# Reordering the first two pairs of tiles: B rows, adapter chains, weight pieces, next columns and block sums

## The edit

The same instructions are issued in another order in the first two pairs, on SyncE, GpSimd, ScalarE and VectorE; TensorE's program is not touched. In the first pair the high and low parts of the 24 weight pieces are interleaved with the adapter columns, the B rows and the adapter chains, the last four pieces (20 to 23) go through other buffers, and ScalarE's first activations wait for the last piece in their own buffer and not for all pieces. GpSimd gathers the second pair's columns between the B rows of the first. The load of the first half of the weights' blocks stands ahead of all of the first pair's stores and waits for one piece less. In the second pair the sums of the second half of the blocks come later on VectorE, the third pair's x and adapter columns earlier.

```diff
-        slot_no = [n % 10 for n in range(len(pieces))]
+        slot_no = [n % 10 for n in range(20)] + [3, 4, 5, 2]
 # SyncE
-            for q in range(2):
+            sp.wait_ge(w_done, len(pieces) - 1)
+            load_blocks(0)
+            for q in range(3):
                 for i in range(2):
                     put(p0, q, i, order=HEAD)
-            sp.wait_ge(w_done, len(pieces))
-            load_blocks(0)
-            for i in range(2):
-                put(p0, 2, i, order=HEAD)
             load_xt(p0 + 2)
+            for i in range(2):
+                put(p0 + 1, 0, i)
             sp.wait_ge(wt_done, 4)
             load_blocks(1)
-            for q in range(2):
-                for i in range(2):
-                    put(p0 + 1, q, i)
+            for i in range(2):
+                put(p0 + 1, 1, i)
 # GpSimd
-            for j in HEAD:
+            for n, j in enumerate(HEAD):
+                if n:
+                    load_a(1, n - 1)
                 for i in range(2):
                     load_b(0, i, j)
             for p in range(1, PAIRS):
-                for i in range(2):
-                    load_a(p, i)
+                if p > 1:
+                    for i in range(2):
+                        load_a(p, i)
 # ScalarE, silu
-                    act.wait_ge(w_done, len(pieces))
+                    act.wait_ge(w_done, [n for n in range(len(pieces)) if slot_no[n] == 2 * q + i][-1] + 1)
 # ScalarE, pair_step
+                if second:
+                    for i in range(2):
+                        a_gu(p + 1, i)
                 if more:
                     operands(p + 1, first=second)
-                    for i in range(2):
-                        a_gu(p + 1, i)
+                    if not second:
+                        for i in range(2):
+                            a_gu(p + 1, i)
 # ScalarE, first pair
             weights(0, 8)
-            for i in (1, 0):
-                a_gu(p0, i, first=True)
-            weights(8, 24)
+            a_gu(p0, 1, first=True)
+            weights(8, 12)
+            a_gu(p0, 0, first=True)
+            weights(12, 16)
             for i in range(2):
                 b(p0, i, 1, head=True)
+            weights(16, 18)
             t_t(p0, 1, 0, first=True)
             t_t(p0, 0, 1, first=True)
             for i in range(2):
                 b(p0, i, 0, head=True)
-            for q in range(2):
-                for i in range(2):
-                    silu(p0, q, i, head=True)
+            weights(18, 20)
+            for i in range(2):
+                silu(p0, 0, i, head=True)
+            weights(20, 24)
+            for i in range(2):
+                silu(p0, 1, i, head=True)
 # VectorE, pair_step
                 if second:
                     blocks_sums(0)
-                    blocks_lo(0)
                 gated(p, 0)
                 if second:
-                    blocks_sums(1)
-                    blocks_lo(1)
+                    blocks_lo(0)
+                    xt(p + 1)
                 else:
                     u2(p)
-                if more:
-                    operand_sums(p + 1, first=second)
-                    if second:
-                        xt(p + 1)
+                if more and not second:
+                    operand_sums(p + 1)
...
                 if second:
+                    blocks_sums(1)
                     gated(p, 1)
+                    for i in range(2):
+                        a_gu(p + 1, i)
+                    blocks_lo(1)
+                    operand_sums(p + 1, first=True)
 # VectorE, first pair
             weights(0, 8)
-            for i in (1, 0):
-                a_gu(p0, i)
-            weights(8, 24)
+            a_gu(p0, 1)
+            weights(8, 12)
+            a_gu(p0, 0)
+            weights(12, 16)
             for i in range(2):
                 b(p0, i, 1, head=True)
             t_chain(p0, 1, 0, first=True, head=True)
             t_t(p0, 1, 0)
             t_chain(p0, 0, 1, head=True)
             t_t(p0, 0, 1)
+            weights(16, 18)
             for i in range(2):
                 b(p0, i, 0, head=True)
+            weights(18, 20)
+            for i in range(2):
+                mul(p0, 0, i, head=True)
+            weights(20, 24)
             dve.wait_ge(w_done, len(pieces))
-            for q in range(2):
-                gated(p0, q, head=True)
+            for i in range(2):
+                turn(p0, 0, i, head=True)
+            gated(p0, 1, head=True)
```

More of the change, by code:

```diff
@@ L248, in build @@
         slots += [s_flat[:, 512 * n:512 * (n + 1)] for n in range(2)]
-        slot_no = [n % 10 for n in range(len(pieces))]
+        slot_no = [n % 10 for n in range(20)] + [3, 4, 5, 2]
+        assert len(pieces) == len(slot_no)
         wt_slots = [*(sums[:, n, :] for n in range(3)), s_flat[:, 0:512]]
@@ L388, in _ @@
             load_xt(p0 + 1)
-            for q in range(2):
+            sp.wait_ge(w_done, len(pieces) - 1)
+            load_blocks(0)
+            for q in range(3):
                 for i in range(2):
                     put(p0, q, i, order=HEAD)
-            sp.wait_ge(w_done, len(pieces))
-            load_blocks(0)
+            load_xt(p0 + 2)
             for i in range(2):
-                put(p0, 2, i, order=HEAD)
-            load_xt(p0 + 2)
+                put(p0 + 1, 0, i)
             sp.wait_ge(wt_done, 4)
             load_blocks(1)
-            for q in range(2):
-                for i in range(2):
-                    put(p0 + 1, q, i)
+            for i in range(2):
+                put(p0 + 1, 1, i)
             with sp.Fori(1, (PAIRS - 2) // 2) as loop:
```

## What the kernel has to compute

```python
def lora_add(base, inp, A, B):
    Ab = A[layer_idx][lora_indices]
    Bb = B[layer_idx][lora_indices]
    t = jnp.einsum('bri,bni->bnr', Ab, inp)
    return base + jnp.einsum('bor,bnr->bno', Bb, t) * SCALE
gate = lora_add(jnp.einsum('bnh,fh->bnf', x, W_gate), x, A_gate, B_gate)
up = lora_add(jnp.einsum('bnh,fh->bnf', x, W_up), x, A_up, B_up)
act = jax.nn.silu(gate) * up
down = lora_add(jnp.einsum('bnf,hf->bnh', act, W_down), act, A_down, B_down)
...
x = x + down
x = x + jnp.einsum('bct,bcd->bdt', x, weights[condition])
```

## Baseline

| | |
|---|---|
| time, median of 3 runs | 927.15 us (926.75 to 929.46) |
| the profiled execution | 927.07 us, span 925.0 us |
| TensorE busy | 892.5 us (96%), mean granted clock 0.984 |
| VectorE busy | 648.0 us (70%) |
| GpSimd busy | 446.1 us (48%) |
| ScalarE busy | 370.1 us (40%) |

### Profiler output for the unedited kernel

How to read it: one execution, slowest core, us unless ns; L and a number is a source line. 1 busy time by engine, 2 the same in 40 slices (tenths; PEclk the granted TensorE clock), 3 DMA queues, 4 the chain that set the end, 5 groups by cost and what they waited for, 6 DMA issues and landing times.

```text
span 925.0 us, 15560 instructions
## 1 busy us (share of the span) xinstructions
PE 892.5 (96%) x4968; PEld 805.5 (87%) x4968; DVE 648.0 (70%) x1195; ACT 370.1 (40%) x691; POOL 446.1 (48%) x423
## 2 busy tenths in 40 slices
PE   8799899999999999999999999499999999999996
PEld 7687788888888888888888888499999999999996
DVE  5767878678678678678678677556666666666664
ACT  5535334334334334334334333433443443443441
POOL 4344345345346345345245244356666666666640
PEclk9899999999999999999999999799999999999998
DMA  8564654554654554654554555677677677677661
GB/s 298 172 202 128 205 160 125 177 153 122 185 155 117 178 155 125 185 157 117 173 167 117 181 161 152 182 189 197 187 198 186 187 195 188 187 195 188 187 171 46
DMA packets 112568, 156.21 MB, mean 169 GB/s; under 512 B 28608, under 2 KB 82496, under 8 KB 112544
## 3 DMA queue, kind: packets, MB, share of 16 engines
q1 hardware_dynamic: 88992, 81.98, 30.1%
q0 software_dynamic: 23552, 73.95, 29.0%
HBM read 124.42 MB, written 31.46 MB: 169 GB/s over the span
## 4 chain that ended last, share of the span: by engine, by line
PE 89%; DMA 3%; DVE 3%; POOL 2%; issue 2%; ACT 1%; SPq 0%; DVEq 0%; ACTq 0%; POOLq 0%
PE ps L1267 30%; PE ps L1144 11%; PE ps L1146 11%; PE ps L1145 11%; PE ps L1174 5%; PE ps L1176 5%; PE ps L1175 5%; PE ps L1205 4%; PE ps L1206 4%; POOL raw L487 2%; DMA s_raw<-in_w_down 1%; DMA raw<-in_b_all,row 1%; PE ps L1290 1%; PE ps L1278 1%; PE ps L1292 1%
## 5 line engine op out<-in xcount | busy, mean ns | idle before, releaser
L487 POOL DMA_INDIRECT raw<-in_b_all,row x96 | 107.1, 1115 | 259.7 <-DVE b_gu L807 245.4
L1144 PE MATMUL ps<-wgu_hi,xt_hi 128*128 128x480 f32 (+2 forms) x544 | 204.1, 375 | 5.4 <-DVE wgu_lo L780 5.4
L1146 PE MATMUL ps<-wgu_hi,xt_lo 128*128 128x480 f32 (+2 forms) x544 | 204.0, 375 | 0.0
L1145 PE MATMUL ps<-wgu_lo,xt_hi 128*128 128x480 f32 (+2 forms) x544 | 203.5, 374 | 0.0
L487 POOL DMA_INDIRECT raw<-in_agu_all,row x128 | 138.4, 1081 | 56.2 <-issue 53.5
L487 POOL DMA_INDIRECT raw<-in_ad_all,row x128 | 132.8, 1038 | 44.4 <-issue 39.8
L807 DVE SCALAR_TENSOR_TENSOR b_gu<-raw,of_lo,b_gu 128x1024 fp32r<-128x1024 f32 (+2 forms) x96 | 109.7, 1170 | 54.4 <-ACT b_gu L557 54.4
L557 ACT ACTIVATE b_gu<-raw 128x1024 fp32r<-128x1024 f32 (+2 forms) x96 | 91.1, 966 | 103.2 <-DMA raw<-in_b_all,row 103.0
L1144 PEld LDWEIGHTS ps<-wgu_hi,xt_hi 128*128 128x128 f32 x544 | 102.5, 188 | 21.2 <-issue 6.2
L1145 PEld LDWEIGHTS ps<-wgu_lo,xt_hi 128*128 128x128 f32 x544 | 102.5, 188 | 15.7
L1146 PEld LDWEIGHTS ps<-wgu_hi,xt_lo 128*128 128x128 f32 x544 | 102.4, 188 | 14.5
(11 more groups left out here) (129 smaller groups left out, 1833.6 us busy)
## 6 DMA issues: line engine op xcount, KB each, us to landing
turned<-blocks SPq DMA_DIRECT2D x64, 256.0 KB
raw<-turned SPq DMA_DIRECT2D x64, 176.0 KB, 4.1
sums<-turned SPq DMA_DIRECT2D x64, 176.0 KB, 4.3
raw<-in_x_cols SPq DMA_DIRECT2D x16, 512.0 KB, 4.9
act_sb<-in_x_rows SPq DMA_DIRECT2D x32, 256.0 KB
out<-act_sb SPq DMA_DIRECT2D x32, 256.0 KB, 2.6
turned<-blocks SPq DMA_DIRECT2D x32, 192.0 KB
sums<-in_w_gu SPq DMA_DIRECT2D x9, 256.0 KB, 4.7
```

The lines of the kernel that those rows point to most:

```text
L487: return nc.gpsimd.indirect_dma_start(to, None, rows, bass.IndirectOffsetOnAxis(at, 0)).then_inc(sem, 16)
L1144: nc.tensor.matmul(ps, x_hi, w_hi, start=(c == 0), stop=False)
L1145: nc.tensor.matmul(ps, x_hi, w_lo, start=False, stop=False)
L1146: last = nc.tensor.matmul(ps, x_lo, w_hi, start=False, stop=(with_a and c == HC - 1))
```

## Expected

The prediction took TensorE, busy 96% of the span, to bound the kernel. Gains of 6.7, 1.1, 3.6 and about 1.3 us sum to 12.7 us, nearly all lasting to the end, giving 914.5 us, range 910 to 920 us.

## Measured

The kernel needs nearly the same time, 0.21% less.

| kernel | median us | runs | lowest to highest us | ratio to the kernel before, 95% interval |
|---|---|---|---|---|
| before | 928.68 | 12 | 925.23 to 930.05 | |
| changed | 926.27 | 12 | 924.75 to 927.87 | 0.9979 (0.9969 to 0.9989) |

The change makes the kernel about 2 us faster: 0.21%, with an interval of 0.11% to 0.31% (2.4 us between the two medians). The forecast was 914.5 us, and its range (910 to 920 us) does not hold the time. The profiled execution of the changed kernel took 925.74 us, with a span of 923.7 us; that of the kernel before took 927.07 us, with 925.0 us.

What follows compares the result with a forecast made beforehand.

Steps and rivals of the forecast that it cites:

- the 12.7 us won at three places: First three pairs: gains of 6.7, 1.1, 3.6 and about 1.3 us, nearly all on TensorE's path, staying until the end.
- The wait ahead of the first pair's adapter products: First pair: B rows split earlier, third slice starts at about 34.0 us, not about a microsecond after 39.7 us: 6.7 us.
- The stops ahead of the second pair's adapter products: Second pair: TensorE's gap before its adapter products goes, 1.1 us.
- The third pair's columns: Third pair: adapter columns, moved ahead of the last block parts, come in time: 3.6 us, plus about 1.3 us of half clock.
- The way the time might have gone up: Late weights and B rows stop TensorE in several places, 10 us more at half clock: about 932 us; chance of slower 0.03.

## Afterwards

### Why the prediction was wrong

The main cause of the measured outcome is a wait of VectorE that the change did not move. VectorE works in program order, and in front of the third slice's B rows, the second pair's x and its columns it has a transpose into a buffer whose last content is still being stored. It stood still for 4.79 us until that store had landed. With VectorE alone reordered, so that these splits come ahead of those transposes, the kernel took 919.81 us (ratio to the kernel before 0.9926, 0.9908 to 0.9945), 6.5 us under the change's 926.27, with the same instructions.

The step of the prediction that failed is the last of its sum: that the 12.7 us won at three places lie "nearly all on TensorE's path, so it stays until the end". It was taken for granted that with TensorE 6 to 7 us earlier everything it needs next would be earlier too. The time fell, but by less than 0.3%, an outcome to which the prediction gave a chance of 0.05.

- **The wait ahead of the first pair's adapter products (forecast 6.7 us).** The mechanism and nearly the size were right: splitting the B rows ahead of the third slice's weights let TensorE start that slice at 35.56 us and not at 41.53, 5.97 us earlier. The last B rows of the two slices ahead of it were split at 34.6 us, where 32.7 had been forecast. The 41.53 us is itself a little late by chance: a kernel with the same program up to there started that slice at 39.84 us, with a shorter half clock.
- **What that gain was worth.** The sum kept all of it; it was given back within one pair. Behind the wait of 4.79 us the B rows were split at 47.36 us, where the kernel before had done it at 46.89. TensorE, through with its products at 46.2 us, stopped for 2.5 and 0.7 us there, and for 1.1 and 0.8 us at the second pair's adapter products, because the next gathers wait for the same splits; half clock followed. By the adapter products of the second pair's second slice the lead was gone (77.99 us against 77.57). With VectorE's splits put ahead, all four stops were gone. With the first slice's two stores alone put back ahead of the 1 MB of block loads the kernel took 923.10 us: the change had also moved them behind those loads, and they landed in 5.1 us and not in 3.4.
- **The stops ahead of the second pair's adapter products (forecast: 1.1 us go).** They grew to 1.9 us. The chain they wait for stands behind the same splits on VectorE: it was ready 1.1 us earlier than before (62.22 us against 63.36), TensorE came 2.1 us earlier.
- **The third pair's columns (forecast 3.6 us and 1.3 us of half clock).** This step came true: the stop and the half clock went, and the lead was 5.5 us at that pair's first slice. But its adapter chains stand behind the same VectorE work as before the change (block low parts, operand sums and their low parts), and were ready only 1.1 us earlier (102.41 us against 103.53). TensorE stopped for 1.02 and 0.82 us for them and for 1.37 us for a sum of the product stage, and 4.0 us of the lead were lost by the third slice. With the splits put ahead and that work cut to a few columns, TensorE's stops fell from 1.87 and 0.82 us to 0.70 and 0.84 us and the half clock went; that pair's third slice came 2.8 us earlier, and the ratio was 0.9885 (0.9859 to 0.9911) against 0.9926. So VectorE's work ahead of the chains is the second cause, 2.8 us by the trace and 2.0 us by the medians. In front of the chains VectorE also waits 2.65 us for the load of the second half of the weights' blocks, and no run moved that load; its share, and the cause of the 1.37 us, stay open.
- **Each part alone.** The first pair's part alone took 928.05 us (0.9997, 0.9979 to 1.0014), the second pair's alone 927.94 us (1.0002, 0.9987 to 1.0016). Neither is worth anything that can be measured, and both together 0.21%. A stop taken away at one place was paid at the next.
- **The way the time might have gone up.** The prediction named several short stops and the clock as the strongest rival, with 932 us. The stops did come, ten of them up to 130 us, but in place of the old ones: 11.5 us together against 11.7.

What stays open: how the 2 us that are left divide between the two parts, since the two alone give no difference; and how much of the 12.7 us forecast a kernel with all stops of both kinds gone would reach. The change with VectorE's splits put ahead, which leaves nothing out, is 0.74% faster than the kernel before, where the forecast amounts to 1.4%.

The error could have been seen in the profile before. Its VectorE timeline has a transpose at 45.31 us with 2.45 us of idle time before it, released by the DMA of the store, and the splits behind it at 46.89 us. That wait cost nothing then, since TensorE had products that need none of these splits until 51.95 us; with TensorE 6 us earlier it could not stay free.

### What to carry to other kernels

When a change brings the busiest engine forward by some microseconds at one place, follow the operands of its next two stages back to their own chain: if that chain holds a wait for something the change does not move (here a store that frees a buffer), the gain ends there. On an engine that works in program order, put what another engine will wait for ahead of what waits for a buffer to be stored. Queue the store that frees such a buffer ahead of large loads that nobody needs yet.

### What the runs showed of the hardware

**A store behind loads.** With 1 MB of block loads issued ahead of it on the same queue, a store of 256 KB landed in 5.1 to 6.3 us (five kernels, median of two stores in each); without them it took 3.4 us in the changed kernel with the stores put back, and 4.6 us in the kernel before with the second pair's part of the change. The Trainium skill, "DMA: Bandwidth & Descriptors", section "Issuing engines are not separate DMA queues", says that DMAs started by ScalarE, SyncE or GpSimd run on the same 16 DMA engines and interleave, whichever engine started them. The trace agrees so far as the loads ahead of the store delay it; both came from SyncE here, so it does not show that for two issuers.

**The clock after short stops.** Whether a row of short stops is followed by half clock (1.2 GHz, 0.50) differed between kernels that do the same up to there. In the changed kernel with VectorE's splits put ahead of its transposes, stops of 1.3, 1.2 and 1.1 us from 28 to 36 us left it at 1.00, and the third slice's products took 10.4 us. With the third pair's B rows also put ahead of VectorE's block and operand work, which changes nothing in that stretch, stops of 0.9, 1.1 and 0.9 us were followed by 0.50 at 36 to 38 us, and the same products took 11.4 us. This last kernel by stretch (length, then busy us and instructions of PE, PEld, DVE, ACT and POOL, granted clock, DMA share, GB/s):

```profile
28.00:36.00 8.00, 5.04 (x20) 3.77 (x19) 5.70 (x10) 4.86 (x9) 6.30 (x6) 0.91 0.45 133
36.00:38.00 2.00, 2.00 (x6) 1.67 (x6) 2.00 (x5) 1.17 (x3) 1.70 (x2) 0.50 0.46 87
```

The spread behind a long stop is larger. The kernel before and the one with the second pair's part alone have the same program up to there and waited 5.2 and 5.3 us; the first then stayed at 0.50 from 38 to 40 us and started its third slice at 41.53 us, the second was back at 1.00 and started it at 39.84 us:

```profile
38.00:40.00 2.00, 2.00 (x12) 1.85 (x11) 1.97 (x3) 1.31 (x3) 0.89 (x2) 1.00 0.57 157
```

So one profiled execution can carry up to 1.7 us that the next one does not, and differences of that size between two traces are not to be explained by the edit. The Trainium skill, "TensorE: Matmul & The Clock Gate", section "Part 1: The HAM clock gate", calls the number of slow matmuls at a kernel's start run-variable for one and the same kernel. These traces agree in kind: here the moments at which the clock fell and rose later in the kernel differed between executions of the same instructions.
